# Reading the expert weight offsets into registers twenty at a time instead of four

## The diff under test

The offsets are read twenty at a time (at tiles 0 and 20) on each engine, and the range check of each value at run time is left out.

```diff
-    DEEP = 4
+    DEEP, PLACES = 4, 20
...
             for s in range(SLOTS + 1):
-                if s % 4 == 0 and s < SLOTS:
-                    _, values = nc.values_load_multi_w_load_instructions(weight_at[0:1, s:s + 4], engines=(mybir.EngineType.PE,), min_val=0, max_val=(E - 1) * WIDTH)
-                    at.update(zip(range(s, s + 4), values))
+                if s % PLACES == 0 and s < SLOTS:
+                    _, values = nc.values_load_multi_w_load_instructions(weight_at[0:1, s:s + PLACES], engines=(mybir.EngineType.PE,), min_val=0, max_val=(E - 1) * WIDTH,
+                                                                         skip_runtime_bounds_check_because="an expert is a count of at most E - 1 first tiles, times WIDTH")
+                    at.update(zip(range(s, s + PLACES), values))
...
             def load_places(s):
-                _, values = nc.values_load_multi_w_load_instructions(weight_at[0:1, s:s + 4], engines=(mybir.EngineType.DVE,), min_val=0, max_val=(E - 1) * WIDTH)
-                at.update(zip(range(s, s + 4), values))
+                _, values = nc.values_load_multi_w_load_instructions(weight_at[0:1, s:s + PLACES], engines=(mybir.EngineType.DVE,), min_val=0, max_val=(E - 1) * WIDTH,
+                                                                     skip_runtime_bounds_check_because="an expert is a count of at most E - 1 first tiles, times WIDTH")
+                at.update(zip(range(s, s + PLACES), values))
...
-                if (s + 1) % 4 == 0 and s + 1 < SLOTS:
+                if (s + 1) % PLACES == 0 and s + 1 < SLOTS:
                     load_places(s + 1)
```

## The computation

```python
# _moe_forward: E = 8 experts, H = 512, top_k = 2
logits = jnp.einsum('bsd,de->bse', x, router_w) + router_b
top_vals, top_idx = jax.lax.top_k(logits, top_k)
...
h = jax.nn.relu(jnp.einsum('td,edh->eth', xf, w1) + b1[:, None, :])
y = jnp.einsum('eth,ehd->etd', h, w2) + b2[:, None, :]
out = jnp.einsum('etd,te->td', y, gf)
```

## The kernel as it stood

| what | value |
|---|---|
| time, median of 3 | 1157.24 us |
| profiled execution: time, span | 1159.96 us, 1158.2 us |
| granted TensorE clock, mean over the span | 0.962 |
| expert loop, first `copy_weights` to last `copy_y` | 422.57 to 551.34 us |
| stretch 485.02 to 499.00 us (four tiles): busy PE, DVE, ACT, POOL | 10.86, 10.98, 9.61, 8.09 us |
| the same stretch: granted clock, DMA share | 1.00, 0.61 |

### Profiler output for the unedited kernel

The page is one execution under the profiler, slowest core; times in us unless marked ns, Lnnn a source line. Parts: engine busy times, 40 slices in busy tenths (PEclk is TensorE's granted clock), DMA queues, the critical chain, the costliest instruction groups (busy, mean ns, idle before and its releaser), DMA issues. The chain is left out here.

```text
span 1158.2 us, 38099 instructions
## 1 busy us (share of the span) xinstructions
PE 1014.6 (88%) x13865; PEld 804.5 (69%) x13868; DVE 742.8 (64%) x2792; ACT 748.8 (65%) x1794; POOL 484.1 (42%) x883
## 2 busy tenths in 40 slices
PE   5899999986787867878899999999999998886864
PEld 2678888854676657767578888888888887422343
DVE  3678888865788478887366565565565564464376
ACT  2688888853687437666367666666666664564467
POOL 1122222215453046556056666666666665113042
PEclk9899999998899879999999999999999999999979
DMA  2543333300000726663374444444454442000001
GB/s 61 129 110 81 81 81 80 79 18 0 1 1 1 296 65 188 193 188 109 98 185 130 114 129 115 120 126 123 116 129 118 118 129 68 28 0 1 0 1 38
DMA packets 70701, 105.60 MB, mean 91 GB/s; under 512 B 12560, under 2 KB 50320, under 8 KB 70384
## 3 DMA queue, kind: packets, MB, share of 16 engines
q1 hardware_dynamic: 68080, 98.84, 31.5%
q0 software_dynamic: 2496, 5.12, 1.7%
HBM read 89.12 MB, written 14.79 MB: 90 GB/s over the span
## 5 line engine op out<-in xcount | busy, mean ns | idle before, releaser
L1716 DVE CUSTOM_DVE_ANT_0 d_p<-bank,d_low 128x289 f32<-128x289 f32 x256 | 110.2, 431 | 105.9 <-PE bank L1604 105.8
L1681 ACT ACTIVATE d_p<-d_p,d_nmax 128x289 f32<-128x289 f32 x256 | 137.4, 537 | 62.2 <-DVE d_nmax L1716 56.3
L1552 POOL TENSOR_TENSOR d_p<-d_p,d_rtotal 128x288 f32<-128x288 f32 x256 | 167.6, 667 | 11.7 <-DVE d_rtotal L1722 11.3
L1604 PE MATMUL bank<-x_keyT,d_q 128*128 128x289 f32 x512 | 154.4, 422 | 2.4 <-DVE d_nmax L1716 1.3
L1730 DVE STREAM_TRANSPOSE d_pT<-d_p 128x288 f32<-128x288 f32 x256 | 120.0, 469 | 55.2 <-POOL d_p L1552 49.2
L1618 PE MATMUL bank<-d_pT,d_xr 32*128 32x128 f32 x4608 | 146.6, 276 | 0.0
L1618 PEld LDWEIGHTS bank<-d_pT,d_xr 32*128 32x128 f32 x4608 | 134.4, 187 | 9.0 <-issue 1.9
L445 ACT ACTIVATE a_p<-a_p,a_nmax 128x257 f32<-128x257 f32 x256 | 116.2, 506 | 31.3 <-DVE a_nmax L482 29.6
L482 DVE CUSTOM_DVE_ANT_0 a_p<-bank,a_low 128x257 f32<-128x257 f32 x256 | 93.8, 422 | 25.5 <-PE bank L395 23.5
L1604 PEld LDWEIGHTS bank<-x_keyT,d_q 128*128 128x128 f32 x512 | 83.2, 189 | 31.5 <-DVE d_nmax L1716 16.1
L353 POOL TENSOR_TENSOR a_edge<-a_vlast,a_p 128x32 f32<-128x32 f32 x64 | 15.8, 246 | 173.9 <-ACT a_p L445 160.7
(11 more groups left out here) (344 smaller groups left out, 2217.2 us busy)
## 6 DMA issues: line engine op xcount, KB each, us to landing
d_xr<-key_rows SPq DMA_DIRECT2D x256, 144.0 KB, 2.9
d_low<-mask_low SPq DMA_DIRECT2D x64, 144.5 KB, 3.3
a_ctT<-in_ctxT SPq DMA_DIRECT2D x64, 128.5 KB, 2.1
a_low<-mask_low SPq DMA_DIRECT2D x64, 128.5 KB, 3.0
c_ct<-in_ctx SPq DMA_DIRECT2D x32, 256.0 KB
key_rows<-c_ct SPq DMA_DIRECT2D x32, 256.0 KB
c_w<-in_L_ffn_w SPq DMA_DIRECT2D x8, 578.0 KB, 10.5
c_w<-expert_out SPq DMA_DIRECT2D x8, 256.0 KB, 4.4
```

The costliest lines, as they stand in the source:

```text
L1552: nc.gpsimd.tensor_tensor(p, p, rtotal[:, b % 2, g:g + 1].broadcast_to([128, EDGE]), ALU.mult).then_inc(normed, 1)
L1604: nc.tensor.matmul(S[u % 2], q[:, b // 4, b % 4, 4 * g:4 * g + 4, :].rearrange("p h q -> p (h q)"), keyT[:, bass.ds(i * EIGHT + b, 1), :]. ...
L1681: nc.scalar.activation(p, p, ACT.Exp, bias=nmax[:, b % 2, g:g + 1], scale=-1.0, accum_out=total[:, b % 2, g:g + 1]).then_inc(exp_made, 1)
L1716: nc.vector.tensor_tensor_reduce(P[:, b % 2, g, 0:KEYS], S[u % 2], low[:, b % 4, :], -1.0, 3.4e38, ALU.add, ALU.min, accum_out=nmax[:, b % ...
```

## Forecast, written ahead of the run

VectorE was taken to set the pace where the change acts. Eight reads gone gave 8 x 2.8 = 22.4 us, less 3.5 us for the two longer reads: net 19 us, so 1138 us, between 1132 and 1147 us.

## Timing with the edit

Run time went down by 0.65%.

The changed kernel takes 1147.47 us (median of 10 runs, 1143.14 to 1149.67), the kernel before 1155.07 us in the 10 runs that go with them (1148.48 to 1159.02). The ratio is 0.9935, with a 95% interval of 0.9911 to 0.9958: faster by 0.65%, some 7.6 us. The profiled execution has a span of 1143.4 us, against 1158.2 us in the profile of before.

What follows compares the result with a forecast made beforehand.

Steps and rivals of the forecast that it cites:

- two waits in each group of four tiles: Expert loop on VectorE: 2.8 us lost per group, some 1.5 us before the copy after a read, the rest on TensorE.
- VectorE sets the pace at 2.73 us a tile: Expert loop: between register reads VectorE works without a gap, one tile every 2.73 us, against a mean of 3.43 us.
- the transfers might not keep up: Loop transfers, busy for 0.6 of the time at 3.43 us a tile, might not keep up at 2.73 us: less gain.
- the second wait of each group is the echo of TensorE's own read: VectorE's wait on TensorE's down product, 13.8 us in nine waits, was taken for the echo of TensorE's read at the same tile.
- 8 x 2.8 = 22.4 us: Eight of ten reads go on each engine, all within the loop, each taking 2.8 us off the path.
- what could go wrong: If the second wait belongs to something other than the reads, about 12 us of gain remain.
- a load of twenty costs between 0.58 and 2.9 us: The two remaining reads: a load lies between 0.58 us of one of four and five times that, 2.9 us.
- the charge of 3.5 us for two places: Both remaining reads and their echoes get longer, each read by at most 1.5 us; 3.5 us charged in all.
- the later stages follow strictly behind the loop: Stages after the expert loop: they follow strictly behind it, so the 22.4 us saved in the loop come off the path.

## Review

### Why the prediction fell short

The prediction was 1138 us, with a range of 1132 to 1147 us; measured are 1147.47 us. The direction was right, the size was not: 19 us were forecast, 7.6 us came. The forecast counted two waits in each group of four tiles as the price of a register read, and only one of them was; part of what the shorter loop did give was then lost in the stages behind it.

**The main cause of the gain is the range check on VectorE.** VectorE sets the loop's pace, and the check of each value holds it for about 0.27 us. With the check left out on VectorE alone, and the offsets still read four at a time, the kernel takes 0.9937 of the time before (1146.51 us beside 1154.38); with twenty at a time and the checks kept, 1.0005. By the traces, fewer reads alone are worth about 1 us, and some 2.1 us once VectorE's check is gone: from the first load to the last bias add, reading four at a time without it took 113.1 and 112.8 us, twenty at a time 111.0 and 110.8. The times don't show it.

**That VectorE sets the pace at 2.73 us a tile** was right: after the change 15 of the 16 steps from tile 3 to tile 19 are 2.73 or 2.74 us, the other is 2.94. The prediction feared that the transfers might not keep up; their busy share rose to 0.78 (from 441 to 455 us), and the pace held.

**That the second wait of each group is the echo of TensorE's own read** is the step that failed. The profile showed 2.8 us lost per group of four: 1.6 us in front of the copy that follows a read, 1.1 us later in the group, in a wait on TensorE. The prediction gave both to the reads, since both came in step with the groups: TensorE, held up by its own read, would keep VectorE waiting for its down product. So it took 8 x 2.8 = 22.4 us. Two further profiles of the same kernel have the first loss and not the second: 120.2 and 119.6 us for the loop instead of 128.8. With TensorE's checked reads left as they were and VectorE's check out, the loop takes 112.1 us, and 112.4 with both checks out, so in these executions TensorE's check has no echo on VectorE. Eight groups were worth 8 x 1.6 = 12.8 us at most; 8 x 1.1 = 8.8 us of the forecast were a wait that two of three profiles do not have. The prediction had named this as what could go wrong, with about 12 us left; the loop gave 11.1 us from the second profile of the kernel before to the second of the changed one (120.2 to 109.1). That the first pair of profiles shows 19.5 us is the long loop of one execution, and no support for the forecast. What makes the wait in that execution stays open, also whether the reads have a part in it there; ScalarE's waits ahead of its copy of the turned rows are longer there too.

**That a load of twenty costs between 0.58 and 2.9 us** was right, and the charge of 3.5 us for two places was too high: it takes 1.59 us, 0.17 us more than the 1.42 us of the old read with its checks. This error worked the other way, by some 3 us.

**That the later stages follow strictly behind the loop** failed by some 4.4 us. In two profiles of one session the loop gave 11.1 us, the span 7.2; from the loop's end to the end of the next attention the changed kernel took 440.2 us instead of 435.9. The stretch from the last bias add to the next layer norm grew by 1.7 us, as the last scatters land 3.65 us after their issue instead of 2.38 and are read back later; the first group of the next attention grew by 1.5 us, with a wait of 1.6 us for rows from memory; and the end of that attention by 1.4 us, at a granted clock of 0.82 instead of 1.00. Why the scatters land later is not shown. It is not the shorter loop alone: with the check left out on VectorE only, the loop was 8 us shorter and they landed after 2.38 us as before. The slow end of the attention is in all four profiles without VectorE's check (VectorE waits 10.1 to 10.3 us for its last product) and in one of four with it (10.0 us; the others 8.7); why the clock falls there stays open.

**The time that the forecast started from** was the median of three runs, 1157.24 us; ten runs of the same kernel give 1155.07 us. That is 2 of the 9.5 us by which the forecast missed. The single errors do not add up to these 9.5 us, as they are read from single profiles, whose time ahead of the loop alone varies between 420.7 and 425.5 us.

### What to carry to other kernels

A register read on the engine that sets the pace costs by its sequencer's instructions, and the range check can be the dearer part: here 1.1 us of the 1.6 us that four values cost. Leave the check out where the range is known, there first; grouping the reads helped little here while each value was still checked (a ratio of 1.0005).

A loss that repeats in step with a suspect is not yet the suspect's. Price the part that has a row of its own (here 1.42 us of load and check), and give the rest to it only if a second execution shows it too. Here the execution with the long loop took 1159.96 us, more than any of the ten timed ones beside it (at most 1159.02): a hint that it might not be typical, but no proof, as a later timed one took 1160.17.

Time saved in one stage need not all reach the end: here some 4 of 11 us were lost in the stages behind the loop. Measure the stretch that follows the change too.

### What the runs showed that was not expected

One program ran the same loop in two forms, about 120 us long in two profiles and 129 us in one. The three come from different sessions, so what the form hangs on, and how often each comes, is not known. The waits of ScalarE from 434 to 530 us tell them apart. In the first profile of before:

```profile
ACT rows_out L1270 <- PE bank L1158: 13.8, 7, 2.3
ACT rows_out L1270 <- remote: 12.7, 7, 2.2
```

and in the third:

```profile
ACT c_hs L1263 <- PE bank L1166: 18.3, 27, 1.6
ACT rows_out L1270 <- PE bank L1158: 3.5, 8, 0.5
```

In the long form ScalarE waits 26.5 us ahead of its copy of the turned rows, 13.8 us of it for TensorE's turn and 12.7 us for a releaser that the profile doesn't name (`remote`); in the short one it waits 3.5 us there, and in 27 steps, 18.3 us in all, for the up product instead.

The checks' price on the engine, 0.27 us a value by the step between tiles, is more than their two instructions last (0.186 + 0.023 us): the rest lies between the instructions. With twenty at a time and the checks kept, the twenty checks at tile 20 start from 485.2 to 490.5 us, 0.28 us apart.
